# A graph layer pair with slice attention: another order of buffers and work in the table build and in the tail

## The diff under test

The build: the products of the four chunks go to four PSUM banks and four buffers of rests (before: two of each). The self product of each layer is taken out of the build and the message products, and each tile's sum begins with it where it began with a zero product. W1 is loaded first and chunk by chunk, and the preparation of the slice weights moves from ahead of tile 0 to tiles 3 to 5. The preparation of the edges is dealt out between the tiles 0 to 3, and the one-hots are made in tiles 4 to 19 (before 2 to 19), 21 steps per tile in four instructions of 5, 5, 5 and 6 (before 19 in three of 4, 6 and 9). Transposed rows are kept in the buffer that held the base rows; the residual and the output bias are added in layer 2. The loops of the build and the output are unrolled.

The tail: the logits of the last tile but one go ahead of the sum of the last tile. Attention and value products work on pairs of heads in block-diagonal 128 x 128 buffers (set to zero by GpSimd in layer 2), so four products stand where eight stood, with half the saves. Saves are shared between ScalarE and VectorE. The output products read the slice weights directly, where each tile's were copied first, and one addition per output tile stands where two stood.

```diff
-LATE = 2
+LATE = 4
-CUTS = (0, 4, 10, SHARE)
+CUTS = tuple(SHARE * q // 4 for q in range(5))
+HOT_FROM = 52
...
+        build_chunk = [bank[n] for n in ("c0", "c1", "t0", "t1")]
...
 gather (GpSimd)
+                    if layer and c == 4 * RING:
+                        nc.gpsimd.memset(pair_area, 0.0).then_inc(pairs_set, 1)
...
 ScalarE
+            for c in range(CH):
+                for k in range(K2):
+                    act.dma_start(wrel[:, k, c * CW:(c + 1) * CW].rearrange("p (r m) -> p r m", r=2),
+                                  W1[2 * c:2 * c + 2, k * P:(k + 1) * P, :].rearrange("r p m -> p r m")).then_inc(ld_w1[c], 16)
...
 VectorE, build
+            def hots(tile, q):
+
+                first = (HOT_FROM + (tile - LATE) * SHARE + CUTS[q]) % STEPS
+                n = min(CUTS[q + 1] - CUTS[q], STEPS - first)
+                one_hots(first, n, 0 if n < CUTS[q + 1] - CUTS[q] else 1)
+                if n < CUTS[q + 1] - CUTS[q]:
+                    one_hots(0, CUTS[q + 1] - CUTS[q] - n, 1)
...
             def rest(tile, c):
-                if c != 1:
-                    dve.wait_ge(lo_ready, tile * CH + max(c - 1, 0) + 1)
+                if tile:
+                    dve.wait_ge(lo_ready, (tile - 1) * CH + c + 1)
                 subtract_hi(tile, c)
...
+            for j in range(LATE, NT):
+                row_stats(j + 1)
+                hots(j, 0)
+                rest(j, 0)
+                row_norm(j + 1)
...
+                hots(j, 1)
+                rest(j, 1)
...
+                hots(j, 2)
+                rest(j, 2)
...
+                hots(j, 3)
+                rest(j, 3)
...
 TensorE, build and messages
-                    pe.wait_ge(self_free, tile + 1)
-                    for k in range(K2):
-                        last = mm(bank["self"][:, 0:D], xT[:, par, k, :], wself[:, k, :], start=(k == 0), stop=(k == K2 - 1))
-                    last.then_inc(self_mm, 1)
...
+            transposes(0)
+            for j in range(NT):
+                products(j, (0, 1, 2))
+                if j + 1 < NT:
+                    transposes(j + 1)
+                if j == 3:
+                    pe.wait_ge(steps_read, 1)
+                    weights_transposed()
+                if j == 4:
+                    logit_weights()
+                products(j, (3,))
+                if j == 1:
+                    steps(edges_ready).then_inc(step_mm, 1)
...
 TensorE, sums of a tile
-                zero(aggs[i % 2], True)
+                for k in range(K2):
+                    mm(aggs[i % 2], base[:, NT - 1 - i, k * P:(k + 1) * P], wself[layer][:, k, :], start=(k == 0), stop=True, skip_group_check=True)
...
             for i in range(NT):
+                if i == NT - 1:
+                    weigh(i - 1)
                 add_tile(1, i)
-                if i:
+                if i == NT - 1:
+                    slices(i - 1)
+                elif i:
                     weigh(i - 1)
-            weigh(NT - 1)
+            pe.wait_ge(xn_ready, 2 * NT)
+            transpose_rows(3 * NT - 1, xn[:, (NT - 1) % 2, :])
+            logits(NT - 1)
             slices(NT - 1)
...
 TensorE, tail
-            for h2 in range(2):
-                rows = slice(h2 * G, (h2 + 1) * G)
-                for a in range(HP):
-                    last = mm(bank[MIX_BANKS[a // 2]][rows, (a % 2) * D:(a % 2 + 1) * D], attT[0:G, a, rows], vo[0:G, 2 * a + h2, :], start=True, stop=True)
+            for a in range(HP):
+                last = mm(bank[MIX_BANKS[a // 2]][:, (a % 2) * D:(a % 2 + 1) * D], attT[:, a, :], vo[:, a, :], start=True, stop=True)
...
+            for j in range(NT):
+                if j > 1:
+                    pe.wait_ge(out_ready, j - 1)
+                for a in range(HP):
+                    last = mm(bank[f"c{j % 2}"][:, 0:D], swT[:, a, j * P:(j + 1) * P], mix[:, a, :], start=(a == 0), stop=(a == HP - 1))
+                last.then_inc(out_mm, 1)
```

More of the change, by code:

```diff
@@ L87, in rgcn_slice_attention @@
         seg = sb("seg", [P, STEPS])
-        wself = sb("wself", [P, K2, D])
+        wself = [sb(f"wself{layer}", [P, K2, D]) for layer in range(2)]
         wlog = sb("wlog", [P, K2, HG])
@@ L271, in _ @@
             assert n == SMALL_LOADS
[L274 to L292, removed]
+            for j in range(NT):
+                if j + 2 < NT:
+                    rows = min(P, N - (j + 2) * P)
+                    sp.wait_ge(xn_ready, j + 1)
+                    sp.dma_start(xin[0:rows, j % 2, :], x[(j + 2) * P:(j + 2) * P + rows, :]).then_inc(xin_full[j % 2], 16)
+                for c in range(CH):
+                    sp.wait_ge(lo_ready, j * CH + c + 1)
+                    sp.dma_start(msg_tiles[0][j, :, c * 2 * ROW:(c + 1) * 2 * ROW],
+                                 parts[:, c, :, :, :].rearrange("p r h d -> p (r h d)")).then_inc(part_sent[c], 16)
             sp.wait_ge(ends_ready, 1)
             with sp.If(sp.value_load(unsorted[0:1, 0:1]) > 0):
-                sp.wait_ge(onehot_ready, 3 * (NT - LATE))
+                sp.wait_ge(onehot_ready, CH * (NT - LATE))
                 for n3, arr in enumerate((src, dst, rel)):
@@ L321, in _ @@
             sp.dma_start(wout, W_out.rearrange("(a p) m -> p a m", p=P)).then_inc(ld_tail, 16)
[L323 to L330, removed]
+            for j in range(NT):
+                rows = TAIL if j == NT - 1 else P
+                sp.wait_ge(out_ready, j + 1)
+                sp.dma_start(out[j * P:j * P + rows, :], res[0:rows, j % 2, :]).then_inc(res_sent[j % 2], 16)
             for par in range(2):
-                sp.wait_ge(res_sent[par], 16 * (NT // 2 + 1))
+                sp.wait_ge(res_sent[par], 16 * (NT // 2))
         @block.gpsimd
@@ L429, in hi, with transform @@
                 act.wait_ge(chunk_mm, tile * CH + c + 1)
-                nc.scalar.copy(parts[:, c, :, 0, :], chunk[c % 2][:, :].rearrange("p (r d) -> p r d", r=2)).then_inc(hi_ready, 1)
+                at = build_chunk[c] if tile < NT else chunk[c % 2]
+                nc.scalar.copy(parts[:, c, :, 0, :], at[:, :].rearrange("p (r d) -> p r d", r=2)).then_inc(hi_ready, 1)
             def mid(tile, c):
[L433 to L439, removed]
+                act.wait_ge(res_ready, tile * CH + c + 1)
+                nc.scalar.copy(parts[:, c, :, 1, :], resid[:, c, :].rearrange("p (r d) -> p r d", r=2)).then_inc(mid_ready, 1)
+            def transform(j):
                 for c in range(CH):
-                    act.wait_ge(part_sent[c], (j + 1) * 16)
+                    if j:
+                        act.wait_ge(part_sent[c], j * 16)
                     hi(j, c)
-                    if c == 2 and more:
-                        save_xT(j + 1, 1 - par)
+                    if c == 0 and j + 1 < NT:
+                        root(j + 1)
+                    if c == 2 and j + 1 < NT:
+                        save_xT(j + 1, base[:, j + 1, :])
                     mid(j, c)
-            for c in range(CH):
-                act.sem_inc(part_sent[c], 16)
             root(0)
[L451 to L459, removed]
+            save_xT(0, base[:, 0, :])
+            for j in range(NT):
+                transform(j)
+                if j == 3:
+                    act.wait_ge(wxT_mm, 1)
+                    for k in range(K2):
+                        nc.scalar.copy(wxT[:, k, :], bank[f"agg{k}"][:, :]).then_inc(wxT_saved, 1)
             def load_x(q):
@@ L486, in split @@
                     send(n - 2)
[L487 to L490, removed]
             load_x(0)
@@ L662, in _ @@
[L662 to L668 removed]
+                    op=ALU.is_equal)
+                if full:
+                    ins.then_inc(onehot_ready, 1)
@@ L670, in _ @@
+            chunk_starts(ch)
+            rest(0, 1)
+            steps_from(ch, 0)
+            rest(0, 2)
+            steps_from(ch, 1)
+            rest(0, 3)
+            row_stats(2)
+            steps_from(ch, 2)
+            rest(1, 0)
+            row_norm(2)
+            for c in range(EC):
+                steps_within(c)
+            rest(1, 1)
+            edge_rows()
+            edge_targets(edges_ready)
+            rest(1, 2)
             ch.done(nc.vector.tensor_scalar(out=key_i, in0=dst_t, scalar1=7, scalar2=None, op0=ALU.logical_shift_right))
+            rest(1, 3)
@@ L725, in hidden @@
                 dve.wait_ge(agg_done, i + 1)
-                steps.done(nc.vector.tensor_tensor(out=rows, in0=hi_mid[i % 2][:, 0:D], in1=rows, op=ALU.add))
+                steps.done(nc.vector.tensor_tensor(out=rows, in0=hi_mid[i % 2][:, 0:D], in1=b1_bo[:, :], op=ALU.add))
                 if i > 1:
@@ L736, in messages @@
                 q, c = n // CH, n % CH
-                if c == 0:
-                    rows = base[:, NT - 1 - q, :]
-                    dve.wait_ge(self_mm, NT + q + 1)
-                    dve.wait_ge(x2_full[q % 2], (q // 2 + 1) * 16)
```

(104 more changed lines are left out.)

325 lines of the change are left out of this document (171 added, 154 removed).

## The program it belongs to

```python
def rgcn(x, W, self_w, b):                       # W: 8 x 256 x 256
    xW = einsum('ni,rio->rno', x, W)             # one table row per node and type
    return segment_sum(xW[edge_type, src], dst) + x @ self_w + b

h = relu(rgcn(layernorm(x), W1, self_w1, b1))
x = x + rgcn(h, W2, self_w2, b2)
y = layernorm(x)
sw = softmax(((y @ W_x + b_x) per head @ W_slice + b_slice) / temperature)   # 2500 x 8 x 64
token = (sw^T @ (y @ W_fx + b_fx)) / (sum of sw + 1e-5)                      # 8 x 64 x 64
q, k, v = token @ W_q, token @ W_k, token @ W_v
out = x + (sw @ (softmax(q k^T / 8) v)) @ W_out + b_out
```

## Baseline

| what | value |
|---|---|
| time, median of 3 runs | 1140.46 us (1139.34 to 1141.75) |
| the profiled execution | 1139.83 us, span 1138.1 us, one core, mean granted clock 0.859 |
| busy share of the span | TensorE 75%, GpSimd 64%, VectorE 40%, ScalarE 26% |
| 100 to 150 us, in the build: busy | TensorE 44.94, VectorE 42.88, GpSimd 32.07, ScalarE 27.02 us; granted clock 1.00 |
| 350 to 450 us, gathers of layer 1: busy | GpSimd 76.54 us in 78 instructions, TensorE 85.45, VectorE 45.32 us |
| 800 to 900 us, gathers of layer 2: busy | GpSimd 75.92 us in 80 instructions, TensorE 71.74, VectorE 30.44 us |
| 1100 to 1138 us, the output products: busy | TensorE 34.30 us, VectorE 16.99 us; granted clock 0.99 |

### One profiled run, no edit

The page is one execution under the profiler, slowest core; times in us unless marked ns, Lnnn a source line. Parts: engine busy times, 40 slices in busy tenths (PEclk is TensorE's granted clock), DMA queues, the critical chain, the costliest instruction groups (busy, mean ns, idle before and its releaser), DMA issues.

```text
span 1138.1 us, 14161 instructions
## 1 busy us (share of the span) xinstructions
PE 849.8 (75%) x3161; PEld 443.2 (39%) x3190; DVE 457.8 (40%) x845; ACT 296.7 (26%) x532; POOL 725.4 (64%) x730
## 2 busy tenths in 40 slices
PE   5699999578888888886755478777776667456588
PEld 3344444234444444442321134444443333223357
DVE  2778888435545444442200235443323221000424
ACT  2255555313323222321100123332222111000132
POOL 2256666577777777777777177777777777775000
PEclk9899999879999999999856688997888776565779
DMA  5244444668878887887755355555555555555002
GB/s 163 105 180 180 184 189 184 226 198 262 260 252 248 255 276 235 270 264 237 215 158 157 118 156 155 152 154 157 154 156 156 157 155 158 156 158 153 1 18 72
DMA packets 81127, 201.56 MB, mean 177 GB/s; under 512 B 16104, under 2 KB 30044, under 8 KB 81084
## 3 DMA queue, kind: packets, MB, share of 16 engines
q0 software_dynamic: 40064, 123.12, 38.2%
q1 hardware_dynamic: 22948, 40.84, 10.0%
q10 hardware_dynamic: 18072, 37.11, 8.8%
HBM read 135.53 MB, written 65.47 MB: 177 GB/s over the span
## 4 chain that ended last, share of the span: by engine, by line
PE 35%; POOL 22%; DMA 22%; issue 19%; DVE 2%; ACT 1%; POOLq 0%; SPq 0%; ACTq 0%; DVEq 0%; PEldq 0%
DMA ring<-msg,idx 20%; POOL ring L366 13%; PE agg L995 9%; POOL area L374 8%; PE c L887 6%; PE agg L997 4%; PE t L958 4%; PE c L1100 3%; PE t L998 2%; PE c L951 2%; DMA msg<-area 1%; PE self L882 1%; PE tr L942 1%; PE c L962 1%; PE t L1090 0%
## 5 line engine op out<-in xcount | busy, mean ns | idle before, releaser
L366 POOL DMA_INDIRECT ring<-msg,idx x626 | 606.5, 969 | 218.1 <-issue 133.7
L887 PE MATMUL c<-area,xT 128*128 128x512 f32 x640 | 303.2, 610 | 24.4 <-DVE area L614 24.4
L995 PE MATMUL agg<-ring,onehot 128*128 x996 | 190.0, 335 | 131.8 <-SPq L314 120.2
L995 PEld LDWEIGHTS agg<-ring,onehot 128*128 x996 | 105.5, 106 | 218.3 <-issue 192.1
L887 PEld LDWEIGHTS c<-area,xT 128*128 128x128 f32 x640 | 118.6, 195 | 152.1 <-issue 90.8
L374 POOL TENSOR_TENSOR area<-area 128x512 bf16<-128x512 f32 x80 | 114.6, 1433 | 99.0 <-ACT area L434 99.0
L997 PE MATMUL agg<-ring,onehot 128*128 x304 | 128.0, 431 | 61.3 <-SPq L314 50.7
L430 ACT CAST area<-c 128x512 bf16<-128x512 f32 x160 | 92.8, 580 | 218.5 <-PE c L887 190.5
L614 DVE TENSOR_TENSOR area<-c,area 128x512 f32<-128x512 f32 x160 | 110.1, 688 | 97.4 <-ACT area L430 96.2
L434 ACT CAST area<-area 128x512 bf16<-128x512 f32 x160 | 99.3, 621 | 74.8 <-DVE area L614 73.2
L998 PE MATMUL t<-ring,onehot 128*128 x332 | 99.9, 301 | 23.9 <-SPq L314 21.2
(11 more groups left out here) (161 smaller groups left out, 608.4 us busy)
## 6 DMA issues: line engine op xcount, KB each, us to landing
msg<-area SPq DMA_DIRECT2D x80, 384.0 KB, 2.3
msg<-area ACTq DMA_DIRECT2D x80, 384.0 KB, 4.1
ring<-msg,idx POOLq DMA_INDIRECT x626, 3.1
xin<-in_x SPq DMA_DIRECT2D x19, 128.0 KB, 2.2
xin<-in_x ACTq DMA_DIRECT2D x19, 128.0 KB, 3.9
out<-onehot SPq DMA_DIRECT2D x19, 128.0 KB, 1.7
area<-in_L_gnn_W ACTq DMA_DIRECT2D x2, 1024.0 KB, 10.3
area<-in_L_gnn_W SPq DMA_DIRECT2D x2, 1024.0 KB, 7.4
```

Source lines behind the costliest of these rows:

```text
L366: nc.gpsimd.indirect_dma_start(ring[:, c % RING, :], None, (msg1, msg2)[layer], bass.IndirectOffsetOnAxis(ap=idx[:, at:at + 1].bitcast(u32 ...
L887: last = mm(chunk[c % 2][:, :], xT[:, par, k, :], wrel[:, k, c * CW:(c + 1) * CW], start=(k == 0), stop=(k == K2 - 1))
L995: last = mm(aggs[i % 2], hot, rows(part * D, (part + 1) * D), start=False, stop=True, skip_group_check=True)
```

## On the chip

Faster: a run takes 4.5% less time than it did.

| | before | after |
|---|---|---|
| median | 1139.9 us | 1087.87 us (1087.81 to 1090.1) |
| ratio | | 0.9552, 95% interval 0.9525 to 0.958 |
| span of the profiled execution | 1138.1 us | 1088.4 us |

What follows compares the result with a forecast made beforehand. Three stages bound the kernel: build (VectorE nearly full), GpSimd's gathers, and tail; the change acts on two. 1140.5 - 25 (build) - 2 (change of layers) - 16 (tail) + 1 (memset), about 1098 us, 8 in 10 between 1081 and 1113.

Steps and rivals of the forecast that it cites:

- Work moved into the gather stages costs nothing: Gather stages of both layers: self products moved into the sums cost nothing there, the added memset about 1 us.
- 392 us per layer: Gather stages: GpSimd issues 313 gathers per layer, one per 1.27 us, and about 392 us per layer stay.
- minus 25: Table build: products end near 190 us, first gather of layer 1 at about 198 instead of 223.47 us.
- the forecast of 8.3 us: Build, tiles 5 to 19: 8.3 us each, from 9.11, less buffer wait (1.2) and base addition (0.4), plus one-hots (0.4).
- The warning that four one-hots might each meet a GpSimd subtraction: Build, uncertain term: a one-hot takes 1.38 us beside GpSimd's subtraction, 0.68 alone; four per tile instead of three could meet one.
- the forecast's slow case: Build: VectorE and GpSimd slow each other to some 12 us per tile, about 1150 us in all; slower 0.03.
- minus 16: Tail: softmax of the last tile but one about 10 us, pairs, saves and copies about 5, output products perhaps 1.

## Afterwards

### Why the prediction was right, and where its sum was off

**The main cause of the outcome.** The kernel went from 1139.9 to 1087.87 us because the table build ahead of the first gather ends 33.0 us earlier (first gather at 190.49 instead of 223.47 us) and the part behind the last gather is 17.6 us shorter (78.1 instead of 95.7 us). In the build, tile 3 is reached 16.7 us earlier, and the steady time of a tile falls from 9.11 to 7.77 us, because VectorE's one-hots and row statistics no longer hold up the trip between ScalarE and VectorE in each chunk; in the tail, moving the softmax of the last tile but one ahead of the last sum gives 10.3 us. The two gather stages, nearly 400 us each, changed by -0.8 and +3.5 us. These are the stages that the forecast named, and the direction and the range held; for the tail its reasons held too, for the build they did not.

**Work moved into the gather stages costs nothing: right within 4 us.** Layer 1 gained the products of its own self weights and lost those of layer 2, and took 398.89 instead of 399.71 us; layer 2 gained products and two additions per tile and took 398.51 instead of 395.00. (The forecast's 392 us per layer was too low for both kernels; its sum uses only the difference.) Of the 3.5 us the memset on GpSimd is 0.98. The rest is in gather instructions that took 1.02 to 1.42 us instead of 0.95 (29 over 1.0 us, against 20 before). About 1.3 us of it come from the change itself: nine gathers that began while VectorE added the output bias, one of the moved additions, took 1.08 to 1.14 us. In eight variants of the changed kernel, all with the memset and the moved products, the stage took 395.3 to 397.8 us, so what is left may be scatter.

**The build, "minus 25": too small by 8 us, and its reason was wrong.** The forecast added 13 us to the first product, 40 for tiles 0 to 3, 12 for tile 4 and 8.3 for each of tiles 5 to 19, so that the products end near 190 us. By the starts of TensorE's products it was 13.67, 38.5, 10.5 and 119.1 us for the 15 tiles, 7.94 each with the three slower ones among them, and the products end at 181.8 us. So the pace is the term that was mis-sized most, by 5.4 us; the five tiles ahead of it give another 3.0, and the start takes 0.7 back.

The forecast put the old 9.11 us down to a nearly full VectorE that waits once per tile, about 1.2 us, for a second pair of buffers, and the new pace to VectorE's sum of work again. But the one wait of VectorE in a tile of before, 1.17 us, was for ScalarE's hi, and the wait for a bank was TensorE's, 0.84 us, with no hi kept waiting for a product. For the new pace four measurements show otherwise:

- With two buffers put back instead of four the pace, the steady time of a tile, stayed 7.77 us.
- With all one-hots taken out from between the tiles VectorE's busy time fell from 23.04 to 11.99 us in 25, and the pace stayed 7.73.
- With the self product put back TensorE was busy for 25.00 us of 25, and the pace rose to 7.95 only.
- With the one-hots out and ScalarE taking hi of the next chunk ahead of mid of this one, the pace fell from 7.73 to 7.09, and TensorE was full.

So the new pace is four round trips of 1.93 us: ScalarE takes hi (0.58 us), VectorE subtracts (0.69), ScalarE takes mid (0.62, the next hi starting 0.53 behind its start), and only then the next hi. No engine is the limit; the order on ScalarE is. That the forecast of 8.3 us came within half a microsecond is therefore luck in part: it was worked out from work that does not set the pace. TensorE's own time is 7.09 us (the forecast had 7.4), to which the self product adds its 0.86: that makes the 7.95 measured with it. The Trainium skill, page "Trainium Kernel Development and Optimization", section "Performance Expectations", says that the busy time of matmuls is a bad measure of how close a kernel is to its roofline. The trace agrees that it hides room: TensorE showed 23.77 us busy of 25 and yet took in 0.86 us more per tile for 0.18 us of pace.

**What the old pace consisted of.** VectorE has about 1.2 us per chunk to spare in that round trip (1.93 less its subtraction of 0.69); more work ahead of a subtraction stretches it. Before, the chunks took 2.35, 1.99, 2.24 and 2.53 us. The uneven one-hots are one part: with pieces of 4, 7 and 10 steps put back into the changed kernel a tile took 8.35 us and the kernel 1096.41 us (0.58 us per tile), and even pieces put into the old kernel took a tile from 9.11 to 8.75 us. The rest lies in the first chunk of a tile, behind the row statistics, and in the one ahead of it, where the old order on ScalarE put the square root of the next tile ahead of hi, so that hi waited for statistics that stood behind the base addition. The change puts the root behind hi and drops that addition, and the 2.35 and 2.53 us of these two chunks became 1.97 and 1.93. That this is the cause is read from the rows; it was not run alone.

**The warning that four one-hots might each meet a GpSimd subtraction: it hardly came true, but it is real.** In a steady tile of the changed kernel they take 0.79, 0.81, 1.14 and 1.04 us; in tile 16 the first started after a subtraction had begun and took 1.63 us, and the tile took 8.96. With ScalarE's order turned and the one-hots in place the same instruction took up to 1.78 us, VectorE was busy for 24.60 us of 25, and the kernel took 1096.94 us, 8.48 us per tile (the forecast's slow case had some 12). The Trainium skill, page "SBUF — State Buffer", section "SBUF: two separate sides", says that VectorE and GpSimd share a pair of ports as an exclusive lock, held for a whole instruction by whoever comes first; on VectorE's side it counts instructions with two inputs in SBUF, as the one-hots are, and some fast modes. The traces agree: where the one-hot starts first it takes 0.79 us and GpSimd's subtraction 1.65; where the subtraction starts first it takes 1.16 and the one-hot 1.78; without one-hots the subtraction takes 1.15.

**The first tiles.** Tile 3 is reached 16.7 us earlier. With the edge preparation put back into two blocks it was reached 4.7 us later and the kernel took 1092.89 us, so dealing it out gives 4.7 us of them. By the same run the transposes for tile 1 came at 20.95 us (25.45 before), 4.5 us that were there without the dealing; there the preparation of the slice weights no longer stands ahead of tile 0, which was not run alone. The other 7.5 us were not taken apart.

**The tail, "minus 16": right, and rightly divided.** The forecast gave the softmax of the last tile but one about 10 us, the pairs, saves and copies about 5, the output products about 1. With the softmax of the last tile but one put back behind the last sum, the stretch from the last gather to the output products rose from 40.0 to 50.3 us and the kernel took 1100.98 us: 13.1 more, of which 10.3 lie in this stretch and belong to the order. Of the other 7.3 us, 5.3 lie ahead of the output products, where the attention has its pairs and shared saves, and 1.9 in the output products and what follows; these parts were not run one by one.

### What to carry to other kernels

When several engines are nearly full, follow the one that goes to and fro with another: here ScalarE waited for VectorE once in each chunk, and the sum of that trip was the pace, whatever the buffers and the busy shares said. Side work on an engine in such a trip should be cut into pieces that fit its gap, all of one size; the same work in larger pieces cost 0.58 us per tile. And before such a trip is broken up, look for what its beat keeps in order: here it let each one-hot start ahead of GpSimd's subtraction, and breaking it cost 9 us.

### What the runs showed of the hardware that was not expected

The same one-hot of 128 x 640 took 0.79 us where it started ahead of GpSimd's subtraction of 128 x 512, 1.78 us where that had just started, and 1.14 us where less of it was left.

Gather instructions of GpSimd took 0.95 us as a rule. In layer 2, 18 of the 21 that began while VectorE worked on two tensors in SBUF took more than 1.0 us before, and 28 of 34 after, up to 1.45 us; of all others none took more than 1.04 us, also beside instructions with one input or with one in PSUM.
